# Spreading an expert tile's chain over more steps and moving the projections of queries and keys in a two-part Trainium2 kernel

## What was changed

The projections of queries and keys of batches 2 and up are made in turn b - 3 instead of b - 2, at steps 16, 18 and 21 (before: 5, 7, 9); their rotation sums and splits follow at steps 24 to 29, and their stacking at steps 3 to 14 of the next turn (before: 17 to 28). Batches 0 and 1 keep the early places, with sums and splits parted by one step. A tile's steps are now: transpose 0, first layer 3 (2), VectorE's bias add 4 (2), tanh 5 (2), product 7 (4), second layer 9 (6), last add 10 (6), fetch of a later tile 12 (6), scatter 14 (6), with the old step in brackets. VectorE reads the maxima's and the sums' results (`minus2`, `divide`) at the begin of the step after the one of their matmuls, ahead of the reductions; the tile's bias add and last add also come ahead of the reductions.

```diff
--- before.py
+++ after.py
@@ -143,12 +143,16 @@
 
 
 
+
+EARLY = 2
 Q_AT, V_AT = (5, 7, 9), 13
-SUM_AT, PART1B_AT, SPLIT_AT, STACK_AT = 12, (14, 15), 13, 17
+SUM_AT, PART1B_AT, SPLIT_AT, STACK_AT = (11, 12), (13, 14), (13, 14), 17
+LATE_Q_AT, LATE_SUM_AT, LATE_STACK_AT = (16, 18, 21), (24, 25), 3
+LATE_PART1B_AT, LATE_SPLIT_AT = {False: (26, 27), True: (34, 35)}, {False: (26, 29), True: (34, 36)}
 O_LAST_AT, OT_AT, S_AT, SCALE_S_AT = 6, 9, 12, 15
 FIRST_TILE, LAST_TILE = STEPS + 26, STEPS * B - 10
 FETCH_FROM = 21
-TX, TH, TM, TY = 0, 2, 4, 6
+TX, TH, PRE, TANH, TM, TY, TADD, SEND, WEIGHTS = 0, 3, 4, 5, 7, 9, 10, 14, 12
 
 
 def first_bank(step):
@@ -211,6 +215,13 @@
 def sums_at(t, step):
 
     return [(b, UNITS[u][0]) for b, u in weighed(t, step - 1) if UNITS[u][0] == UNITS[u][1]]
+
+
+def projected(t, step, early, late):
+
+    out = [(t + 2, early.index(step))] if 0 <= t + 2 < EARLY and step in early else []
+    late = late[t + 3 == EARLY] if isinstance(late, dict) else late
+    return out + ([(t + 3, late.index(step))] if EARLY <= t + 3 < B and step in late else [])
 
 
 def second_events(t, step):
@@ -233,11 +244,10 @@
     for i in range(NB - 1):
         if step == KH * UNITS.index((i, i)) + 11 and batch(t):
             out.append(("o", t, i))
-    if batch(t + 2):
-        if step in Q_AT:
-            out.append(("q", t + 2, Q_AT.index(step)))
-        if step == V_AT:
-            out.append(("v", t + 2, 0))
+    for b, k in projected(t, step, Q_AT, LATE_Q_AT):
+        out.append(("q", b, k))
+    if batch(t + 2) and step == V_AT:
+        out.append(("v", t + 2, 0))
     for kind, after in (("tx", TX), ("th", TH), ("ty", TY)):
         out += [(kind, k, 0) for k in tiles_at(t, step, after)]
     return out
@@ -700,11 +710,13 @@
                 for kind, b, k in second_events(t, step):
                     if kind == "m":
                         max_rows(b, k)
-                    if kind == "ty" and b + TRING < TILES:
-                        fetch_tile(b + TRING)
-                if batch(t + 2) and STACK_AT <= step < STACK_AT + 12:
-                    stack(t + 2, 2 * (step - STACK_AT))
-                    stack(t + 2, 2 * (step - STACK_AT) + 1)
+                at = STACK_AT if t + 2 < EARLY else LATE_STACK_AT
+                if batch(t + 2) and at <= step < at + 12:
+                    stack(t + 2, 2 * (step - at))
+                    stack(t + 2, 2 * (step - at) + 1)
+                for k in tiles_at(t, step, WEIGHTS):
+                    if k + TRING < TILES:
+                        fetch_tile(k + TRING)
                 if t == 1 and step == FETCH_FROM:
                     sp.wait_ge(route, ROUTE_SCORE)
                     sp.wait_ge(exp_route, 1)
@@ -1231,10 +1243,10 @@
                         exp_logits()
                     elif kind == "tx":
                         copy_tile(b)
-                    elif kind == "th":
-                        tanh_tile(b)
-                if step in PART1B_AT and batch(t + 2):
-                    part1b(t + 2, PART1B_AT.index(step))
+                for k in tiles_at(t, step, TANH):
+                    tanh_tile(k)
+                for b, k in projected(t, step, PART1B_AT, LATE_PART1B_AT):
+                    part1b(b, k)
 
             for turn in ALL_TURNS:
                 for t1, t2, step in steps_of_turn(turn):
@@ -1659,22 +1671,23 @@
                         route_score()
                 for n in sorts(t, step):
                     row_to_sort(n)
+                for kind, b, k in second_events(t, step - 1) if step > 0 else ():
+                    if kind == "m":
+                        minus2(b, k)
+                    elif kind == "o":
+                        divide(b, k)
+                for k in tiles_at(t, step, PRE):
+                    tile_pre(k)
+                for k in tiles_at(t, step, TADD):
+                    tile_add(k)
                 for ahead in range(step, step + 2) if step % 2 == 0 and batch(t + 1) else ():
                     for n in max_banks(ahead):
                         reduce_max(t + 1, n)
                 for kind, b, k in second_events(t, step):
                     if kind == "q":
                         rope(b, k)
-                    elif kind == "m":
-                        minus2(b, k)
-                    elif kind == "o":
-                        divide(b, k)
                     elif kind == "s":
                         keep_s(b)
-                    elif kind == "th":
-                        tile_pre(b)
-                    elif kind == "ty":
-                        tile_add(b)
                 for k in tiles_at(t, step, TM):
                     tile_hid(k)
                 for b, i in sums_at(t, step):
@@ -1883,15 +1896,13 @@
                 (i, j), h = UNITS[step // KH], step % KH
                 if batch(t) and i == j:
                     zero_behind(t, i, h)
-                if step == SUM_AT and batch(t + 2):
-                    for k in range(2):
-                        rope_sum(t + 2, k)
-                if step == SPLIT_AT and batch(t + 2):
-                    for k in range(2):
-                        split(t + 2, k)
+                for b, k in projected(t, step, SUM_AT, LATE_SUM_AT):
+                    rope_sum(b, k)
+                for b, k in projected(t, step, SPLIT_AT, LATE_SPLIT_AT):
+                    split(b, k)
                 if step == SCALE_S_AT and batch(t - 1):
                     scale_s(t - 1)
-                for k in tiles_at(t, step, TY):
+                for k in tiles_at(t, step, SEND):
                     send_tile(k)
 
             g.memset(ident[:], 0.0).then_inc(ident_done, 1)
```

## The program it belongs to

```python
# x: (8, 512, 128)
xn = _layernorm(x)                        # first part
x = x + _L0_attn_ref(xn) * silu(_L0_ffn_ref(xn))
xn = _layernorm(x)                        # second part
s = _L1_attn_ref(xn)
g = silu(_L1_ffn_ref(xn))
x = x + s * g

def _L1_attn_ref(x):                      # 16 heads of 8, 4 key heads
    q = (x @ Wqa @ Wqb).reshape(b, s, H, D)
    kv = (x @ Wkva @ Wkvb).reshape(b, s, KVH, D, 2)
    q, k, v = _rope(q), _rope(kv[..., 0]), kv[..., 1]
    ...
    w = softmax(where(causal, -inf, einsum('bqhd,bkhd->bhqk', q, k) * scale))
    return einsum('bhqk,bkhd->bqhd', w, v).reshape(b, s, E) @ Wout + bout

def _L1_ffn_ref(x):                       # 8 experts, each token goes to its best
    xn = x * rsqrt(mean(x * x) + EPS) * rms_w
    scores = softmax(xn @ gate_w.T)
    for e in range(E):
        h = silu(xn @ W1[e] + b1[e])
        ye = h @ W2[e] + b2[e]
        out = where((argmax(scores) == e)[..., None], ye, out)
    return out * max(scores)
```

## The kernel as it stood

| | |
|---|---|
| time, median of 3 runs | 931.74 us (931.08 to 933.99) |
| the profiled execution | 933.6 us, span 931.8 us |
| TensorE (PE) busy | 762.5 us, 82% |
| VectorE (DVE) busy | 556.9 us, 60% |
| ScalarE (ACT) busy | 467.5 us, 50% |
| GpSimd (POOL) busy | 426.9 us, 46% |
| mean granted TensorE clock | 0.914 of full speed |

### Profiler output for the unedited kernel

One profiled execution on the slowest core, in us unless ns is written; L12 is line 12 of the kernel. 1 busy time (PEld: TensorE's weight loads), 2 busy tenths in 40 slices (PEclk: granted clock), 3 DMA queues, 4 the chain that ended last, 5 costly groups with the idle time before them and its releaser, 6 DMA issues.

```text
span 931.8 us, 15977 instructions
## 1 busy us (share of the span) xinstructions
PE 762.5 (82%) x5531; PEld 385.9 (41%) x5531; DVE 556.9 (60%) x1335; ACT 467.5 (50%) x912; POOL 426.9 (46%) x601
## 2 busy tenths in 40 slices
PE   3488898999999998788768858989898989888860
PEld 1224343434343443344333425555555555454430
DVE  4234636353535343367879847778887876775326
ACT  1366666666666655511344434555545544554651
POOL 4454444444444344435456843544545353423325
PEclk9689999999999999895778879999999988999975
DMA  3996955555555555326022153252534324222133
GB/s 80 123 156 74 183 69 69 69 69 69 69 68 68 68 70 68 43 99 152 4 40 51 36 131 103 66 119 75 106 124 96 104 69 100 93 96 93 65 91 90
DMA packets 78256, 79.69 MB, mean 86 GB/s; under 512 B 9511, under 2 KB 70929, under 8 KB 78176
## 3 DMA queue, kind: packets, MB, share of 16 engines
q1 hardware_dynamic: 75040, 73.66, 42.2%
q0 software_dynamic: 2272, 4.22, 1.6%
q10 hardware_dynamic: 864, 0.79, 0.8%
HBM read 13.37 MB, written 9.34 MB: 24 GB/s over the span
## 4 chain that ended last, share of the span: by engine, by line
PE 52%; DVE 15%; issue 11%; POOL 9%; ACT 8%; SPq 3%; DMA 1%; ACTq 0%; POOLq 0%; DVEq 0%
PE av_er L771 8%; PE ring_mr_pv L990 6%; PE ring_mr_pv L755 6%; DVE ffn_stack L1573 4%; PE misc L1044 4%; PE misc L1036 4%; PE av_er L971 3%; PE misc L809 3%; PE misc L796 3%; PE ring_mr_pv L949 3%; PE misc L817 2%; PE ring_mr_pv L945 2%; ACT squares_experts L1093 2%; DVE parts_rows L1612 2%; SPq L676 2%
## 5 line engine op out<-in xcount | busy, mean ns | idle before, releaser
L1093 ACT ACTIVATE squares_experts<-ring_mr_pv 128x512 f32<-128x512 f32 x320 | 186.4, 602 | 150.3 <-PE ring_mr_pv L755 147.2
L1197 ACT ACTIVATE q_stack_probs<-av_er 128x512 f32<-128x512 f32 x320 | 174.7, 592 | 90.1 <-PE av_er L971 88.9
L1573 DVE TENSOR_REDUCE ffn_stack<-ring_mr_pv 128x1 f32<-128x512 f32 (+3 forms) x352 | 206.7, 633 | 18.8 <-PE ring_mr_pv L949 16.7
L1748 POOL TENSOR_SCALAR_AFFINE_SELECT squares_experts<-squares_experts 128x640 f32<-128x640 f32 (+2 forms) x192 | 86.6, 483 | 194.0 <-ACT squares_experts L1093 194.0
L755 PE MATMUL ring_mr_pv<-q_stack_probs,k_stack_tiles 96*128 96x512 bf16 (+3 forms) x512 | 118.7, 308 | 11.6 <-DMA q_stack_probs<-parts_rows 11.6
L945 PE MATMUL ring_mr_pv<-mask,ident_b 64*128 64x128 bf16 (+2 forms) x704 | 111.2, 259 | 9.6 <-DVE ffn_stack L1573 8.1
L1845 POOL TENSOR_SCALAR_AFFINE_SELECT q_stack_probs<-q_stack_probs 128x512 f32<-128x512 f32 x128 | 82.7, 672 | 66.2 <-ACT q_stack_probs L1197 65.7
L771 PE MATMUL av_er<-squares_experts,v_ones_stack 128*32 128x512 f32 (+3 forms) x1024 | 98.8, 459 | 6.1 <-POOL squares_experts L1748 6.1
L1870 POOL DMA_INDIRECT expert_out<-sg_tile_out,squares_experts x39 | 39.4, 1011 | 134.4 <-DVE sg_tile_out L1628 132.7
L755 PEld LDWEIGHTS ring_mr_pv<-q_stack_probs,k_stack_tiles 96*128 96x128 bf16 x512 | 42.1, 100 | 118.0 <-ACT squares_experts L1093 52.8
L809 PE MATMUL misc<-xnT_tanh,ffn_stack 128*128 128x512 f32 x96 | 52.3, 626 | 15.7 <-DVE ffn_stack L1298 13.8
(11 more groups left out here) (209 smaller groups left out, 1389.4 us busy)
## 6 DMA issues: line engine op xcount, KB each, us to landing
k_stack_tiles<-squares_experts SPq DMA_DIRECT2D x39, 578.0 KB, 3.3
q_stack_probs<-parts_rows SPq DMA_DIRECT2D x96, 128.0 KB, 4.6
k_stack_tiles<-parts_rows SPq DMA_DIRECT2D x90, 128.0 KB, 6.8
sorted_rows<-nobody SPq DMA_DIRECT2D x1, 2515.5 KB, 21.2
squares_experts<-sorted_rows SPq DMA_DIRECT2D x39, 64.5 KB, 3.1
prep_project<-prep_project SPq DMA_DIRECT2D x36, 64.0 KB
ffn_stack<-prep_project SPq DMA_DIRECT2D x36, 64.0 KB
x_all<-L_attn_hidden_states SPq DMA_DIRECT2D x8, 256.0 KB, 9.4
```

The costliest lines, as they stand in the source:

```text
L1093: nc.scalar.activation(squares[:, c % 2, slot], ring[:, n % RING], ACT.Square)\
L1197: nc.scalar.activation(probs[:, u % 2, group_at(n)].rearrange("p h q -> p (h q)"), er[:, n % ER], ACT.Exp, scale=EXP_SCALE).then_inc(exp_d ...
L1573: nc.vector.tensor_reduce(maxima[:, i, h0:h0 + heads], mr[:, (MB * b + n) % MR, 0:heads * keys].rearrange("p (h k) -> p h k", h=heads), AX ...
L1748: g.affine_select(out=view, in_=view, compare_op=ALU.is_ge, fill=0.0, base=0, pattern=pattern, channel_multiplier=-1).then_inc(masked1.sem, 1)
```

## Measured

Faster: a run takes 2.7% less time than it did.

The changed kernel takes 906.12 us (median of 4, 902.50 to 911.93) against 931.89 us; the ratio is 0.9726, 95% interval 0.966 to 0.979. Its four runs took 902.5, 902.5, 909.7 and 911.9 us at mean granted clocks of 0.929, 0.927, 0.920 and 0.917, and the profile is of the first; those of before spread by 3 us. So single profiles are read for mechanisms and the ratios for sizes.

What follows compares the result with a forecast made beforehand. TensorE was taken to set the second part's pace; about 14 us of waits, 1 for masks and stacking, 1 or 2 for clock, less 2 or 3 for the tail and 3 for VectorE: about -12, 920 us, 8 in 10 within 908 to 930.

Steps and rivals of the forecast that it cites:

- the tail: End of the kernel: the last scatter goes out some eight steps later, costing 2 or 3 us.
- the return of the clock: TensorE in the second part: a higher granted clock may return 1 or 2 us.
- The term of the waits themselves: Tile chain: two thirds of TensorE's 14.7 us for exponentials and 7.0 us for maxima should go, about 14 us.
- TensorE bounds the tile stage: Second part, 525 to 825 us: TensorE sets the pace, with 38.6 of 300 us idle.
- the small reads: VectorE's bank readers at a step's begin: help a little more; TensorE waits 2.5 us on them at the second layer.
- Earlier stacking brings about 1 us: GpSimd's split moving off the masks (1.3 us of TensorE's waits) and the earlier stacking: about 1 us together.
- VectorE's load takes back 3 us: Second part: VectorE, busy 61.7 of 75 us, limits how far TensorE can close up, costing 3 us.
- The rival that a later read of the banks holds TensorE: Misc banks, read a step later: TensorE waits 0.3 us more at some 44, tail grows, about 938 us; slower 0.09.

## Review

### Why the prediction was wrong in size

The kernel became 25.8 us faster (931.9 to 906.1 us); the forecast was 12 us, with 908 us as the low end. The direction and the mechanism in the tile stage held. The sum failed in three of its terms: the span before the first tile was put at nothing and gave 6.7 us, the tail was to grow by 2 or 3 us and shrank by 3.4, and the return of the clock was put at 1 or 2 us and came to some 5 by the medians (10.0 in the profiled runs). The term of the waits themselves was near: idle time in the tile stage was to fall by 13 us, all of its terms taken together, and fell by 10.9.

**Main cause.** Lists that are worked off in order were unblocked, first ScalarE's. It stood 66.7 us at the tiles' tanh ahead of exponentiations that TensorE needs: putting the tanh alone one step later took 11.9 us off (ratio 0.9872). SyncE's list, which issues the transfers, is the second. Spreading all of a tile's steps (bias add, tanh, product, adds, loads and scatter, here called the chain) takes the tile's loads to step 12, behind the stacking copies in SyncE's list, and by itself gave nothing (931.7 us), with 21.2 us of TensorE's time in the tile stage spent waiting for tile rows. Moving the projections (with the sums and splits parted), which alone gave 0.8%, has the splits done long before the stacking, so SyncE no longer waits for them (21.2 us with the tile chain alone spread, none with both). With both, TensorE's wait for rows in the stage is 10.8 us, its whole idle time there 25.7 for 39.2 us, and the time 908.2 us. The 10.4 us of waiting for rows that went are the larger part of the 15 us by which the pair exceeds the sum of its parts. That the late load costs time was tried directly: issuing only the rows earlier under the spread chain took some 8 us off, though the weights, left behind the copies, then made TensorE wait 14.3 us.

This road is not the only one, and the parts overlap. With the projections left at their early places, VectorE's early reads of small results and the parted sums brought the spread chain from 931.7 to 919.0 us; with the projections moved, the early reads were worth 2 us, which is not clear of the noise. Which of the two edits did it in the first case is open.

The Trainium skill, page "TensorE: Matmul & The Clock Gate", section "Architectural detail: the array is 16× 32×32, not 1× 128×128", says that ScalarE and VectorE take their instructions strictly in order. By that, a tanh whose input is late holds every exponentiation behind it, and the trace agrees with its 66.7 us. The Trainium skill's page "DMA: Bandwidth & Descriptors", section "Issuing engines are not separate DMA queues", calls the issuing sequencer's time usually small relative to the transfer. For a tile's rows the trace agrees (0.59 us of SyncE, 2.9 us to the landing). For a row of copies the sum is what counts here: twelve stacking copies kept SyncE for 7.97 us.

**Step by step.**

- TensorE bounds the tile stage, idle 38.6 of 300 us. Right: 89% busy there before, 92% after (288.3 of 314.2 us).
- Two thirds of TensorE's 21.7 us of waits for exponentials and maxima should go. Right: 7.2 us are left. The idle time of the whole tile stage fell by less, 10.9 us (36.8 to 25.9), where the terms of the sum made 13 (14, 1 for the stacking and about 1, not priced, for the small reads, less 3): a new wait of 12.2 us for tile rows came in that the forecast did not have, and other short waits shrank by some 8 us. That these two set off most of each other is luck.
- A higher clock may return 1 or 2 us: mis-sized. TensorE's busy time in the stage fell 10.0 us for the same matmuls, with the mean granted clock from 0.97 to 0.99. The clock rounds to 3% and 1% lost, an estimate of 7 us between the two stages from those two figures and lengths (335.1 x 0.03 - 314.2 x 0.01); the rest is not settled. The profiled execution took 902.5 us, the median is 906.1: with the other terms taken from the profile, some 5 us are left of the 25.8 for this one (25.8 - 10.9 - 6.7 - 3.4, an estimate). In the changed kernel with VectorE's small reads put back, the same idle time (25.7 us) went with 7.2 us more busy time at a mean clock of 0.96, so the return is not fixed by the idle time alone.
- Before the first tile: left out of the sum. The first tile's first layer starts 6.7 us earlier (553.9 to 547.2 us), its transposition 6.0 (552.3 to 546.3). The transposition starts at 545.0 to 546.3 us in each of the four kernels that part the sums and splits of batches 0 and 1, whether their chain is spread, their projections moved or their small reads early, and at 547.6 to 552.3 in the four that do not. So the parting is the likely cause, though no run has it alone, and what wait it removes was not isolated. The late projections need not be there for it: with them put back the transposition starts at 545.3. (Batch 2's splits come at steps 34 and 36; the steps 24 to 29 hold for the batches behind it.)
- The tail grows by 2 or 3 us for the later scatter: wrong sign. It shrank by 3.4 us (42.8 to 39.4), or by 2.5 from the last tile's transposition (44.7 to 42.2).
- Earlier stacking brings about 1 us: wrong. It was looked at as GpSimd's masks (1.3 us of TensorE's waits) and not as SyncE's list, and beside the rest of the change moving the projections, and the stacking with them, is worth 13 us (919.0 us without it, 906.1 with it). How much of the 13 goes through SyncE's list is open: SyncE's 16.9 us at the split are gone, but TensorE's wait for rows falls only from 14.6 to 12.2 us.
- VectorE's load takes back 3 us: not seen as such. Its busy time in the stretch from 600 to 675 us rose from 61.7 to 64.0 us of 75, and TensorE's waits for its maxima are gone.
- The rival that a later read of the banks holds TensorE did not come about: with these reads put back in the changed kernel it took 908.2 us, within the runs of the full change (902.5 to 911.9). Its 938 us doesn't follow from its own figures either: 44 waits of 0.3 us alone are 13 us, which makes some 945.

Why the tail shrank is seen in GpSimd's order of work, before and after (start, us; the scatter is DMA_INDIRECT, the masks AFFINE_SELECT):

```profile
892.30 0.63 POOL L1845 TENSOR_SCALAR_AFFINE_SELECT q_stack_probs<-q_stack_probs 128x512 f32<-128x512 f32 x1 [4.38 <-ACT q_stack_probs L1197]
894.27 0.98 POOL L1870 DMA_INDIRECT expert_out<-sg_tile_out,squares_experts  x1 [1.34 <-DVE sg_tile_out L1628]
895.26 1.81 POOL L1845 TENSOR_SCALAR_AFFINE_SELECT q_stack_probs<-q_stack_probs 128x512 f32<-128x512 f32 x3
```

```profile
865.59 0.98 POOL L1883 DMA_INDIRECT expert_out<-sg_tile_out,squares_experts  x1 [0.16 <-issue]
866.58 1.23 POOL L1858 TENSOR_SCALAR_AFFINE_SELECT q_stack_probs<-q_stack_probs 128x512 f32<-128x512 f32 x2
868.22 0.98 POOL L1883 DMA_INDIRECT expert_out<-sg_tile_out,squares_experts  x1 [0.41 <-issue]
```

Before, GpSimd stood 1.34 us at the last tile's add with three masks behind it, and TensorE then stood 2.64 us for the last weighted sum (0.75 us after). After, the last scatter comes behind the masks and waits for nothing. The scattered rows are still read back in time, as that read does not end last: the attention's output does. With the chain spread alone the tail is 39.5 us, with the tanh alone moved 42.5 and with the projections alone 42.1, so it is the chain that brings it.

### What to carry to other kernels

In a software pipeline of in-order lists, count what stands behind a waiting instruction on every engine, the one that issues the transfers too: twelve copies of 0.66 us each are a busy engine to the load behind them. One tanh placed a step too early in each tile cost this kernel 11.9 us. A part of a change that measures as nothing can be hiding a gain that another part sets free, so undo parts from the full change as well as adding them alone; and an edit that measures as nothing in the full change (the early small reads) may still count where another part is missing. If less waiting is forecast on a TensorE whose granted clock is under 1.00, size the clock's return from the stretches at the lower level and not as a remainder, and give it a wide range.

### What the runs showed of the hardware

TensorE's clock fell after a long stand, and also where it was busy most of the time. In stretches of 4 us, first of the kernel before and then of the one after:

```profile
776.00:780.00 4.00, 3.52 (x21) 0.86 (x21) 2.69 (x5) 2.11 (x5) 0.00 (x0) 0.71 0.58 69
780.00:784.00 4.00, 3.54 (x18) 2.69 (x18) 1.66 (x4) 1.25 (x4) 0.31 (x1) 0.50 0.45 53
784.00:788.00 4.00, 4.00 (x36) 2.34 (x35) 3.40 (x8) 2.17 (x5) 0.67 (x1) 0.93 0.46 167
```

```profile
752.00:756.00 4.00, 0.12 (x1) 0.14 (x1) 1.53 (x3) 0.77 (x2) 2.68 (x3) 1.00 0.52 182
756.00:760.00 4.00, 4.00 (x23) 1.87 (x23) 1.02 (x2) 1.40 (x3) 1.21 (x2) 0.57 0.35 129
760.00:764.00 4.00, 3.59 (x39) 2.17 (x38) 2.93 (x6) 2.32 (x5) 0.98 (x1) 1.00 0.50 177
```

Before the first of these rows TensorE had been busy 3.89 and 3.13 us of two stretches of 4, and the clock fell to 0.71 and then 0.50 (1.2 GHz) all the same. At 0.50 TensorE got 18 matmuls through in 3.54 us of busy time; a stretch at 0.93 held 36 in 4.00. The kinds of matmul differ between stretches, so here is one kind, the eight of a tile's second layer, at a clock of 1.00 and at 0.50 (start, us, from the chain of waits before):

```profile
711.37 1.13 PE misc L1044 x8
780.51 2.08 PE misc L1044 x8
```

In the kernel after, the 3.94 us stand for a tile's rows was followed by 4 us at 0.57 with 23 matmuls, so that the late load cost about 4 us of standing and, as an estimate from that row (4 x 0.43), 1.7 us of slower work: a stand can cost more than its length. SyncE took 0.6 to 0.7 us to issue most stacking copies of 64 KB, 0.67 (the middle one) for those of 16 KB, and 0.56 us for a load of 578 KB: in these runs the cost goes by the copy and not by its size.
